# Loaded weights, factors, x and context laid out by partition in DRAM

## The chip, the cores and the metric

The kernel runs on 8 cores of one Trainium2 chip, each with its own 64 x 4 = 256 tokens and its own copy of all weights. The cores exchange nothing. The time is the device time in microseconds of the slowest core.

## The reference

Four residual blocks on `x` (32 sequences of 64 tokens, width 256, float32), with a context of the same shape:

```python
x = x + xattn(layernorm(x), ctx)          # 16 heads of 128, 4 kv heads; rms-normed q, k; rope; keys = 64 of ctx + 64 causal of x
x = x + layernorm(x) @ sum_r(factors[r]) / sqrt(8) + bias                     # 8 factors of 256 x 256
x = x + mla(layernorm(x), ctx, seg_id)    # low rank: q 96, kv 64; 16 heads; a window of 9 keys around seg_id
x = x + (silu(gate) * (h @ W_up.T)) @ W_down.T                                # width 1024
#   h = rmsnorm(x, ln2_w); gate = h @ W_in.T + mod * (h @ A) @ B
#   mod = 0.1 * tanh(attention(rmsnorm(x, ln1_w)) @ A)
```

The weights of the first block: `wq` 256 x 2048, `wk`, `wv`, `wk_ctx`, `wv_ctx` 256 x 512, `wo` 2048 x 256. Of the last: `W_in`, `W_up` 1024 x 256, `W_down` 256 x 1024.

## The kernel before, in words

Each core holds its 256 tokens as two tiles of 128 partitions (TT = 2) and the width of 256 as two chunks of 128 (CK = 2). All weights come to SBUF once and stay; nearly all loads are issued by SyncE (SP), in the order in which they stand in the function `_(sp)` (L268 to L325). Its first 21 loads wait for nothing: x, the transposed context `cT`, `wk_ctx`, `wk`, a table `first` (masks, cosines and sines, norm weights), the first quarter of `wq` (g = 0), `wv_ctx`, `wv`, the three other quarters of `wq`, the four quarters of `wo`, then the small ones `key_w`, `wkv`, `late` (constants of the later blocks), `wqr`, `bias` and `seg`. `key_w`, `wkv` and `late` count on one semaphore, `late_in`, so who waits for it waits for all three; the profile names the last. Behind them SP waits until the keys and values of the first block are projected, then loads `mla_q`, `mla_v` and the eight factors (the first straight into `fsum`, the others through two buffers, each added by GpSimd, L379), then `mod_w`, `w_upT`, `w_inT`, and at last `wb` and `w_downT`.

The helper `weights` (L271, L272) loads a matrix of 256 x n as "(c p) n -> p c n": partition p takes row p and row 128 + p, so one DMA of 128 partitions has 256 rows of n floats. `wq` is taken by columns, so a quarter has 256 rows of 512 floats out of rows of 2048. `wo`, taken by 512 rows, gives 512 rows of 256 floats. `mla_q`, `mla_v` and `mod_w` are laid by partition already: one row for each of 128 partitions.

The first block multiplies in split precision: a weight is read raw, ScalarE (L517) or VectorE (L955) writes its high part, VectorE (L938) the low part, and TensorE makes three matmuls of them (L111 to L113). ScalarE's order of these high parts is wk, wq 0, wv, wq 1. TensorE runs a list of projections of 128 tokens by 512 columns (`CHUNKS`): context keys, keys of x, queries g = 0, g = 1, g = 2, then the second tile's context keys (L1289), and behind these `fold_key_weights` (L1406), which waits for `late_in`. Each engine runs its own list in order, so what stands behind L1406 on TensorE waits with it.

Of the kernel before, what the change touches and what calls it, by code (L numbers as in the profile page):

```python
# [115 lines left out]
def program(nc, dram):  # L116
    with ExitStack() as ctx:  # L117
# [3 lines left out]
        s = {n: ctx.enter_context(nc.semaphore(n)) for n in SEMAPHORES}  # L121
# [146 lines left out]

        @block.sync
        def _(sp):  # L270
            def weights(dst, src, sem):  # L271
                sp.dma_start(dst, dram[src].rearrange("(c p) n -> p c n", p=P)).then_inc(sem, 16)  # L272

            sp.dma_start(xres[:], dram["x"].rearrange("(t p) d -> p t d", p=P)).then_inc(s["x_in"], 16)
            weights(cT[:], "ctxT", s["ctx_in"])
            weights(wkc[:], "wk_ctx", s["ctx_in"])
            weights(wks_raw[:], "wk", s["ks_in"])
            sp.dma_start(first[:], dram["first"]).then_inc(s["tables_in"], 16)

            def query_weights(g):  # L280
                sp.dma_start(wq_raw[:, g], dram["wq"][:, g * QW:(g + 1) * QW].rearrange("(c p) n -> p c n", p=P)
                             ).then_inc(s[f"wq_in{g}"], 16)

            query_weights(0)
            weights(wvc[:], "wv_ctx", s["vc_in"])
            weights(wvs_raw[:], "wv", s["vs_in"])
            for g in range(1, G):
                query_weights(g)
            for g in range(G):
                sp.dma_start(wo[:, g * HPG:(g + 1) * HPG],  # L290
                             dram["wo"][g * QW:(g + 1) * QW, :].rearrange("(h p) n -> p h n", p=P)).then_inc(s[f"wo_in{g}"], 16)
            sp.dma_start(key_w[:], dram["key_w"]).then_inc(s["late_in"], 16)
            weights(wkv[:, :, 0:KC], "wkvc", s["late_in"])
            sp.dma_start(late[:], dram["late"]).then_inc(s["late_in"], 16)
            sp.dma_start(wqr_raw[:], dram["wqr"].rearrange("k (h r) -> k h r", h=H)).then_inc(s["wqr_in"], 16)
            sp.dma_start(bias[:], dram["ffn_bias"].partition_broadcast(P)).then_inc(s["seg_in"], 16)
            sp.dma_start(seg_i[:], dram["seg"]).then_inc(s["seg_in"], 16)

            sp.wait_ge(s["chunk_ready"], KEYS_END)
            sp.wait_ge(s["v_ready"], 4)  # L300
            sp.dma_start(mla_q[:], dram["mla_q"]).then_inc(s["mla_q_in"], 16)
            sp.dma_start(mla_v[:], dram["mla_v"]).then_inc(s["mla_v_in"], 16)
            for r in range(RANK):
                if r >= 2:

                    sp.wait_ge(s["fadd_done"], max(1, r - 2))
                dst = fsum[:] if r == 0 else fac[:, r % 2]
                sp.dma_start(dst, dram["factors"][r].rearrange("(c p) n -> p c n", p=P)).then_inc(s[f"fac_in{r % 2}"], 16)

            sp.wait_ge(s["job_ready"], 9)  # L310
            sp.dma_start(mod_w[:], dram["mod_w"]).then_inc(s["mod_in"], 16)
            sp.wait_ge(s["chunk_ready"], NC)
            weights(wg_raw[:, CK:2 * CK], "w_upT", s["wg_in"])
            weights(wg_raw[:, 0:CK], "w_inT", s["wg_in"])

            sp.wait_ge(s["wmul_done"], 1)
            for k in range(3):
                sp.dma_start(wb[32 * k:32 * k + RA, :], dram["wb"]).then_inc(s["wb_in"], 16)

            sp.dma_start(wd_raw[:], dram["w_downT"].rearrange("(f p) n -> p f n", p=P)).then_inc(s["wd_in"], 16)  # L320
            for t in range(TT):
                sp.wait_ge(of("x_done", t), 4)
                sp.dma_start(dram["out"][t * P:(t + 1) * P, :], xres[:, t]).then_inc(s["stored"], 16)
            sp.wait_ge(s["stored"], 16 * TT)
# [1540 lines left out]
def layout(inputs):  # L1865

    a = {}
    for n in ("wq", "wk", "wv", "wo", "wk_ctx", "wv_ctx"):
        a[n] = inputs["L0_xattn_" + n]
    a["factors"], a["ffn_bias"] = inputs["L0_ffn_factors"], inputs["L0_ffn_bias"]  # L1870
    w = {n: np.asarray(inputs["L1_xattn_W_" + n]) for n in ("kvc", "dq", "uq", "qr", "uk", "kr", "uv", "o")}
    def by_partition(x):

        return x.reshape(-1, P, x.shape[1]).transpose(1, 0, 2).reshape(P, -1)

    f = {n: np.asarray(inputs["L1_ffn_" + n]) for n in ("ln1_w", "ln2_w", "Wq", "Wk", "Wv", "Wo", "A", "B", "W_in_base", "W_up_base", "W_down")}
    norms = np.stack([f["ln1_w"], f["ln2_w"]]).reshape(2, CK, P).transpose(2, 0, 1).reshape(P, -1)
    c = tables()
    late = dict(wdq=by_partition(w["dq"]), wa=by_partition(f["A"]), cos_k=c["cos_k"], sin_k=c["sin_k"], key_no=c["key_no"],
                same_head=c["same_head"], small=np.concatenate([norms, c["quarter"]], 1))  # L1880
    nw = [np.asarray(inputs[f"L0_xattn_{n}_norm_w"]) for n in ("q", "k")]
    a.update(ident=c["ident"],
             first=np.concatenate([c["masks"], c["cos_t"], c["sin_t"]] + [np.tile(w, (P, 1)) for w in nw] + [nw[1][:, None]], 1),
             late=np.concatenate([late[n] for n in LATE], 1),
             key_w=np.concatenate([w["kvc"].T, w["kr"]], 1), wkvc=w["kvc"], wqr=w["qr"],
             mla_q=np.concatenate([by_partition(w["uq"].T), by_partition(w["uk"].T)], 1),
             mla_v=np.concatenate([by_partition(w["uv"].T), by_partition(w["o"])], 1),
             mod_w=np.concatenate([by_partition(x) for x in (f["Wq"].T, f["Wk"].T, f["Wo"], f["Wv"])], 1),
             wb=f["B"], w_inT=f["W_in_base"].T, w_upT=f["W_up_base"].T, w_downT=f["W_down"].T)
    shared = {"in_" + k: np.ascontiguousarray(v) for k, v in a.items()}  # L1890
    x = np.asarray(inputs["x"]).reshape(CORES, TOK, D)
    ctx = np.asarray(inputs["ctx_2048"]).reshape(CORES, TOK, D)
    seg = np.asarray(inputs["itok_BxS_0_1023"]).reshape(CORES, TT, P)
    return [dict(shared, in_x=np.ascontiguousarray(x[k]), in_ctxT=np.ascontiguousarray(ctx[k].T),
                 in_seg=np.ascontiguousarray(seg[k].T)) for k in range(CORES)]


# [8 lines left out]
```

## Time and profile before

| | before |
|---|---|
| median of 3 runs, us | 178.21 (178.2 to 179.89) |
| the profiled execution, us | 178.04 |
| its span on the slowest core (6), us | 176.2 |
| spans of cores 0 to 7, us | 172.6, 175.7, 175.6, 173.1, 175.6, 174.1, 176.2, 174.1 |
| busy share of PE, DVE, ACT, POOL on core 6 | 86%, 59%, 56%, 51% |
| DMA on core 6 | 10608 packets, 19.03 MB, mean 108 GB/s |
| of them on SP's queue | 10448 packets, 18.76 MB |
| granted TensorE clock, mean of core 6 | 0.998 |

How to read it: the span goes from the first to the last instruction of a core; the time of an execution lies a little above the span of its slowest core. Every core has times of its own from its own start. Engines are PE (TensorE matmuls), PEld (its weight loads), DVE (VectorE), ACT (ScalarE), POOL (GpSimd) and SP. A DMA of 128 partitions is spread over the core's 16 DMA engines; a packet is one row that one of them moves. The busy share of the DMA engines can come out a little over 1 in a short stretch, as packets are put down to the stretch in which they start.

### The profile page before, as it was taken

To read this page: it belongs to the slowest core of one execution; us is meant where nothing else is said; L and a number is where in the kernel's file an instruction comes from. 1 tells how busy PE (TensorE), PEld (TensorE's weight loads), DVE (VectorE), ACT (ScalarE), POOL (GpSimd) and SP (SyncE) were. 2 spreads that over 40 slices of the span, in tenths; PEclk is the share of its full clock that TensorE was granted. 3 is DMA by queue.
4 is the path that set the end of the run, shared out by engine and by line. 5 is a ranking of instruction groups with operands and counts; after the bars stand their busy time and mean duration, and the time that the engine had idled before them with its cause. 6 is when DMAs were issued, how large, how long until landed. Compare 5 with 4: busy or idle time off the path is not lost. (4 is left out here: it accounts for less than half of the span.)

```text
span 176.2 us, 3262 instructions; the slowest of 8 cores (172.6 to 176.2 us)
## 1 busy us (share of the span) xinstructions
PE 151.2 (86%) x1090; PEld 116.4 (66%) x1090; DVE 104.3 (59%) x230; ACT 98.8 (56%) x309; POOL 90.1 (51%) x96
## 2 busy tenths in 40 slices
PE   0376977797998999999989986998999989978993
PEld 0123554484986976999868754776877767766892
DVE  1634679899679654525415479149656532869760
ACT  2126593799597588566426673444772467336320
POOL 1243346765798939777406997549443560052000
PEclk9999999999999999999999999999999999999999
DMA  5799999319982111249854000000000000000010
GB/s 153 207 241 265 326 304 254 100 33 372 279 331 87 55 45 59 60 138 306 334 118 165 4 2 0 4 2 0 4 0 0 4 0 0 4 0 0 0 33 32
DMA packets 10608, 19.03 MB, mean 108 GB/s; under 512 B 1040, under 2 KB 7376, under 8 KB 10208
## 3 DMA queue, kind: packets, MB, share of 16 engines
q1 hardware_dynamic: 10448, 18.76, 34.5%
q8 instruction: 9, 0.15, 0.3%
q10 hardware_dynamic: 144, 0.07, 0.1%
q14 instruction: 7, 0.06, 0.1%
HBM read 18.56 MB, written 0.26 MB: 107 GB/s over the span
## 5 line engine op out<-in xcount | busy, mean ns | idle before, releaser
L372 POOL TENSOR_TENSOR prob<-prob,s_inv 128x512 f32<-128x512 f32 x16 | 17.1, 1066 | 22.2 <-DVE s_inv L1012 19.6
L351 POOL TENSOR_TENSOR rs<-ms,minus_half 128x4 f32<-128x4 f32 x12 | 14.1, 1178 | 10.5 <-DVE ms L945 10.0
L359 POOL TENSOR_TENSOR qr<-qc,qs 128x512 f32<-128x512 f32 x10 | 12.7, 1269 | 6.9 <-DVE qs L979 6.9
L615 ACT ACTIVATE probT<-t_ps 128x512 f32<-128x512 f32 x16 | 9.5, 596 | 11.0 <-PE t_ps L1371 10.9
L1397 PE MATMUL out_ps<-wo,att 128*128 128x256 f32 x64 | 15.2, 381 | 0.0
L566 ACT ACTIVATE sq<-q_ps 128x128 f32<-128x128 f32 x48 | 12.6, 283 | 3.9 <-PE q_ps L113 3.5
L1397 PEld LDWEIGHTS out_ps<-wo,att 128*128 128x128 f32 x64 | 11.5, 190 | 1.6 <-issue 0.4
L602 ACT ACTIVATE prob<-s_ps,s_bias 128x128 f32<-128x128 f32 x32 | 11.3, 376 | 1.2 <-DVE s_bias L987 1.1
L396 POOL TENSOR_TENSOR qf<-qc,qs 128x256 f32<-128x256 f32 x8 | 6.0, 752 | 10.8 <-DVE qs L1070 10.8
L1371 PE MATMUL t_ps<-ident,prob 128*128 128x128 f32 x64 | 9.9, 277 | 1.9 <-POOL prob L372 1.9
L566 ACT ACTIVATION_READ_ACCUMULATOR sq<-q_ps 128x1 f32 x48 | 10.3, 215 | 0.0
L415 POOL TENSOR_TENSOR wg_lo<-wg_raw,wg_hi 128x512 fp32r<-128x512 f32 x8 | 10.2, 1271 | 0.0
L977 DVE TENSOR_TENSOR qc<-qn,cos_w 128x512 f32<-128x512 f32 x10 | 9.3, 932 | 0.9 <-POOL qr L359 0.9
L379 POOL TENSOR_TENSOR fsum<-fsum,fac 128x512 f32<-128x512 f32 x7 | 9.0, 1285 | 1.7 <-DMA fac<-in_factors 1.7
L1371 PEld LDWEIGHTS t_ps<-ident,prob 128*128 128x128 f32 x64 | 7.4, 140 | 3.6 <-POOL prob L372 2.3
L968 DVE TENSOR_TENSOR qn<-q_ps,rs 128x512 f32<-128x512 f32 x12 | 8.2, 685 | 2.5 <-POOL rs L351 1.5
L111 PE MATMUL q_ps<-wq_hi,xT_lo 128*128 128x512 f32 x16 | 7.4, 462 | 2.5 <-DVE wq_lo L938 1.4
L609 ACT ACTIVATE prob<-sq 128x512 f32<-128x512 f32 x8 | 5.0, 631 | 7.0 <-DVE sq L1004 6.9
L1358 PE MATMUL s_ps<-keysT,qT 128*128 128x128 f32 x64 | 8.5, 276 | 0.2 <-ACT prob L602 0.2
L1358 PEld LDWEIGHTS s_ps<-keysT,qT 128*128 128x128 f32 x64 | 8.1, 191 | 0.7 <-issue 0.4
L1010 DVE TENSOR_REDUCE s_sum<-prob 128x8 f32<-128x512 f32 x8 | 5.5, 685 | 5.0 <-ACT prob L609 5.0
L1383 PE MATMUL o_ps<-probT,vals 128*128 128x256 f32 x32 | 8.4, 385 | 0.0
(244 smaller groups left out, 427.8 us busy)
## 6 DMA issues: line engine op xcount, KB each, us to landing
mla_v<-in_mla_v SPq DMA_DIRECT2D x1, 2560.0 KB, 15.0
wq_raw<-in_wq SPq DMA_DIRECT2D x4, 512.0 KB, 15.0
wo<-in_wo SPq DMA_DIRECT2D x4, 512.0 KB, 16.3
fac<-in_factors SPq DMA_DIRECT2D x7, 256.0 KB, 2.7
mla_q<-in_mla_q SPq DMA_DIRECT2D x1, 1280.0 KB, 7.1
mod_w<-in_mod_w SPq DMA_DIRECT2D x1, 1024.0 KB, 8.3
wg_raw<-in_w_upT SPq DMA_DIRECT2D x1, 1024.0 KB, 10.3
wg_raw<-in_w_inT SPq DMA_DIRECT2D x1, 1024.0 KB, 12.4
```

The costliest lines, as they stand in the source:

```text
L351: pool.tensor_tensor(rs[:, j % 2], ms[:, j % 2], minus_half[:, 0:G], ALU.pow).then_inc(s["rs_done"], 1)
L359: pool.tensor_tensor(qr[:, n % 2], qc[:], qs[:], ALU.add).then_inc(s["radd_done"], 1)
L372: pool.tensor_tensor(p, p, along(s_inv[:, v % 2, 0:blocks], 2, 512 // blocks), ALU.mult).then_inc(s["pn_done"], 1)
L379: pool.tensor_tensor(fsum[:], fsum[:], fac[:, r % 2], ALU.add).then_inc(s["fadd_done"], 1)
L415: pool.tensor_tensor(wg_lo[:, row, cols], wg_raw[:, row, cols], wg_hi[:, row, cols].bitcast(F32), ALU.subtract).then_inc(s["wglo_done"], 1)
L566: last = act.activation(sq[:, g], q_ps[j % 2][:, g * HD:(g + 1) * HD], ACT.Square, accum_out=ss[:, j % 2, g:g + 1])
L602: last = act.activation(prob[:, b, k * P:(k + 1) * P], s_ps[:, k * P:(k + 1) * P], ACT.Exp, bias=s_bias[:, b, k:k + 1], accum_out=s_sum[:, ...
L615: act.activation(probT[:, v % 2], t_ps[:], ACT.Copy).then_inc(s["pt_done"], 1)
L977: dve.tensor_tensor(qc[:], qn[:, j % 2], along(cos_w[:, k], 1, G), ALU.mult)
L1358: pe.matmul(s_ps[:, k * P:(k + 1) * P], qT[:, b, q, 2 * h:2 * h + 2].rearrange("p h t -> p (h t)"), keysT[:, SPT * t + q, g], start=k == 0 ...
L1371: last = pe.transpose(t_ps[:, k * P:(k + 1) * P], prob[:, v % 2, k * P:(k + 1) * P], ident[:])
L1397: last = pe.matmul(out_ps[:, t * D:(t + 1) * D], att0[:, u % 2, h], wo[:, g * HPG + h], start=g == 0 and h == 0, stop=g == G - 1 and h == ...
```

## The change

The host lays out the matrices that the core loads in pieces so that what a partition takes is contiguous in DRAM (`by_partition` in `layout`): row p then holds all chunks of partition p one behind the other. `wq` becomes four such arrays for its quarters, `wo` four, the factors eight. The loads become one row for each partition: x, ctxT and each factor 2 KB instead of two of 1 KB; wk_ctx, wk, wv_ctx, wv and each quarter of wq 4 KB instead of two of 2 KB; each quarter of wo 4 KB instead of four of 1 KB; w_upT and w_inT 8 KB instead of two of 4 KB; w_downT 8 KB instead of eight of 1 KB. `wkvc` is laid by partition too, but its destination keeps a stride, so its pieces of 256 B stay. The bytes, the destinations in SBUF, the order of the DMAs and all instructions of the other engines are the same. The layout is made on the host ahead of the run.

```diff
@@ -268,18 +268,21 @@
 
         @block.sync
         def _(sp):
+            def rows(dst, src, sem):
+
+                sp.dma_start(dst.rearrange("p c n -> p (c n)"), src).then_inc(sem, 16)
+
             def weights(dst, src, sem):
-                sp.dma_start(dst, dram[src].rearrange("(c p) n -> p c n", p=P)).then_inc(sem, 16)
-
-            sp.dma_start(xres[:], dram["x"].rearrange("(t p) d -> p t d", p=P)).then_inc(s["x_in"], 16)
+                rows(dst, dram[src], sem)
+
+            weights(xres[:], "x", s["x_in"])
             weights(cT[:], "ctxT", s["ctx_in"])
             weights(wkc[:], "wk_ctx", s["ctx_in"])
             weights(wks_raw[:], "wk", s["ks_in"])
             sp.dma_start(first[:], dram["first"]).then_inc(s["tables_in"], 16)
 
             def query_weights(g):
-                sp.dma_start(wq_raw[:, g], dram["wq"][:, g * QW:(g + 1) * QW].rearrange("(c p) n -> p c n", p=P)
-                             ).then_inc(s[f"wq_in{g}"], 16)
+                rows(wq_raw[:, g], dram["wq"][g], s[f"wq_in{g}"])
 
             query_weights(0)
             weights(wvc[:], "wv_ctx", s["vc_in"])
@@ -287,10 +290,9 @@
             for g in range(1, G):
                 query_weights(g)
             for g in range(G):
-                sp.dma_start(wo[:, g * HPG:(g + 1) * HPG],
-                             dram["wo"][g * QW:(g + 1) * QW, :].rearrange("(h p) n -> p h n", p=P)).then_inc(s[f"wo_in{g}"], 16)
+                rows(wo[:, g * HPG:(g + 1) * HPG], dram["wo"][g], s[f"wo_in{g}"])
             sp.dma_start(key_w[:], dram["key_w"]).then_inc(s["late_in"], 16)
-            weights(wkv[:, :, 0:KC], "wkvc", s["late_in"])
+            sp.dma_start(wkv[:, :, 0:KC], dram["wkvc"].rearrange("p (c n) -> p c n", c=CK)).then_inc(s["late_in"], 16)
             sp.dma_start(late[:], dram["late"]).then_inc(s["late_in"], 16)
             sp.dma_start(wqr_raw[:], dram["wqr"].rearrange("k (h r) -> k h r", h=H)).then_inc(s["wqr_in"], 16)
             sp.dma_start(bias[:], dram["ffn_bias"].partition_broadcast(P)).then_inc(s["seg_in"], 16)
@@ -304,8 +306,7 @@
                 if r >= 2:
 
                     sp.wait_ge(s["fadd_done"], max(1, r - 2))
-                dst = fsum[:] if r == 0 else fac[:, r % 2]
-                sp.dma_start(dst, dram["factors"][r].rearrange("(c p) n -> p c n", p=P)).then_inc(s[f"fac_in{r % 2}"], 16)
+                rows(fsum[:] if r == 0 else fac[:, r % 2], dram["factors"][r], s[f"fac_in{r % 2}"])
 
             sp.wait_ge(s["job_ready"], 9)
             sp.dma_start(mod_w[:], dram["mod_w"]).then_inc(s["mod_in"], 16)
@@ -317,7 +318,7 @@
             for k in range(3):
                 sp.dma_start(wb[32 * k:32 * k + RA, :], dram["wb"]).then_inc(s["wb_in"], 16)
 
-            sp.dma_start(wd_raw[:], dram["w_downT"].rearrange("(f p) n -> p f n", p=P)).then_inc(s["wd_in"], 16)
+            weights(wd_raw[:], "w_downT", s["wd_in"])
             for t in range(TT):
                 sp.wait_ge(of("x_done", t), 4)
                 sp.dma_start(dram["out"][t * P:(t + 1) * P, :], xres[:, t]).then_inc(s["stored"], 16)
@@ -1865,14 +1866,17 @@
 def layout(inputs):
 
     a = {}
-    for n in ("wq", "wk", "wv", "wo", "wk_ctx", "wv_ctx"):
-        a[n] = inputs["L0_xattn_" + n]
-    a["factors"], a["ffn_bias"] = inputs["L0_ffn_factors"], inputs["L0_ffn_bias"]
+    def by_partition(x):
+
+        return x.reshape(-1, P, x.shape[1]).transpose(1, 0, 2).reshape(P, -1)
+
+    x0 = {n: np.asarray(inputs["L0_xattn_" + n]) for n in ("wq", "wk", "wv", "wo", "wk_ctx", "wv_ctx")}
+    for n in ("wk", "wv", "wk_ctx", "wv_ctx"):
+        a[n] = by_partition(x0[n])
+    a["wq"] = np.stack([by_partition(x0["wq"][:, g * QW:(g + 1) * QW]) for g in range(G)])
+    a["wo"] = np.stack([by_partition(x0["wo"][g * QW:(g + 1) * QW]) for g in range(G)])
+    a["factors"], a["ffn_bias"] = np.stack([by_partition(x) for x in np.asarray(inputs["L0_ffn_factors"])]), inputs["L0_ffn_bias"]
     w = {n: np.asarray(inputs["L1_xattn_W_" + n]) for n in ("kvc", "dq", "uq", "qr", "uk", "kr", "uv", "o")}
-    def by_partition(x):
-
-        return x.reshape(-1, P, x.shape[1]).transpose(1, 0, 2).reshape(P, -1)
-
     f = {n: np.asarray(inputs["L1_ffn_" + n]) for n in ("ln1_w", "ln2_w", "Wq", "Wk", "Wv", "Wo", "A", "B", "W_in_base", "W_up_base", "W_down")}
     norms = np.stack([f["ln1_w"], f["ln2_w"]]).reshape(2, CK, P).transpose(2, 0, 1).reshape(P, -1)
     c = tables()
@@ -1882,16 +1886,17 @@
     a.update(ident=c["ident"],
              first=np.concatenate([c["masks"], c["cos_t"], c["sin_t"]] + [np.tile(w, (P, 1)) for w in nw] + [nw[1][:, None]], 1),
              late=np.concatenate([late[n] for n in LATE], 1),
-             key_w=np.concatenate([w["kvc"].T, w["kr"]], 1), wkvc=w["kvc"], wqr=w["qr"],
+             key_w=np.concatenate([w["kvc"].T, w["kr"]], 1), wkvc=by_partition(w["kvc"]), wqr=w["qr"],
              mla_q=np.concatenate([by_partition(w["uq"].T), by_partition(w["uk"].T)], 1),
              mla_v=np.concatenate([by_partition(w["uv"].T), by_partition(w["o"])], 1),
              mod_w=np.concatenate([by_partition(x) for x in (f["Wq"].T, f["Wk"].T, f["Wo"], f["Wv"])], 1),
-             wb=f["B"], w_inT=f["W_in_base"].T, w_upT=f["W_up_base"].T, w_downT=f["W_down"].T)
+             wb=f["B"], w_inT=by_partition(f["W_in_base"].T), w_upT=by_partition(f["W_up_base"].T),
+             w_downT=by_partition(f["W_down"].T))
     shared = {"in_" + k: np.ascontiguousarray(v) for k, v in a.items()}
     x = np.asarray(inputs["x"]).reshape(CORES, TOK, D)
     ctx = np.asarray(inputs["ctx_2048"]).reshape(CORES, TOK, D)
     seg = np.asarray(inputs["itok_BxS_0_1023"]).reshape(CORES, TT, P)
-    return [dict(shared, in_x=np.ascontiguousarray(x[k]), in_ctxT=np.ascontiguousarray(ctx[k].T),
+    return [dict(shared, in_x=np.ascontiguousarray(by_partition(x[k])), in_ctxT=np.ascontiguousarray(by_partition(ctx[k].T)),
                  in_seg=np.ascontiguousarray(seg[k].T)) for k in range(CORES)]
 
 
```

## Rows read from the trace of the kernel before

**Rows 1.** Cores: span, mean granted TensorE clock.

```profile
core 0: 172.6 us, clock 1.000
...
core 6: 176.2 us, clock 0.998
core 7: 174.1 us, clock 0.990
```

**Rows 2.** Waits of core 6: engine, line, released by: us in total, times, longest.

```profile
ACT wq_hi L517 <- DMA wq_raw<-in_wq: 4.6, 2, 3.1
...
POOL fsum L379 <- DMA fac<-in_factors: 1.7, 2, 1.3
PEld n_ps L1406 <- DMA late<-in_late: 1.6, 1, 1.6
```

**Rows 3.** Timeline of core 6: start, us, instruction [idle before, its releaser].

```profile
20.82 1.06 ACT L517 ACTIVATE wq_hi<-wq_raw 128x1024 fp32r<-128x1024 f32 x1 [1.50 <-DMA wq_raw<-in_wq]
...
21.91 1.23 DVE L938 TENSOR_TENSOR wq_lo<-wq_raw,wq_hi 128x1024 fp32r<-128x1024 f32 x1 [0.73 <-ACT wq_hi L517]
...
23.29 0.47 PE L111 MATMUL q_ps<-wq_hi,xT_lo 128*128 128x512 f32 x1 [1.45 <-DVE wq_lo L938]
...
31.11 1.98 PE L1289 MATMUL q_ps<-wkc,cT 128*128 128x512 f32 x4 [0.65 <-DVE qn L968]
33.85 0.66 PE L1406 MATMUL n_ps<-key_w 64*128 64x64 f32 x4 [0.76 <-DMA late<-in_late]
```

**Rows 4.** The same projection and L1406 on core 0.

```profile
19.60 0.48 PE L111 MATMUL q_ps<-wq_hi,xT_lo 128*128 128x512 f32 x1
...
30.00 0.66 PE L1406 MATMUL n_ps<-key_w 64*128 64x64 f32 x4 [0.59 <-DMA late<-in_late]
```

**Rows 5.** The same on core 7.

```profile
19.94 0.47 PE L111 MATMUL q_ps<-wq_hi,xT_lo 128*128 128x512 f32 x1 [0.24 <-DVE wq_lo L938]
...
31.13 0.66 PE L1406 MATMUL n_ps<-key_w 64*128 64x64 f32 x4 [1.38 <-DMA late<-in_late]
```

**Rows 6.** Windows: core 6, last two rows core 7; at a row's end DMA share, GB/s.

```profile
4.40:8.80 4.40, 1.37 (x5) 0.63 (x5) 2.72 (x10) 0.77 (x2) 1.24 (x2) 1.00 0.73 207
8.80:17.60 8.80, 6.26 (x13) 2.85 (x14) 3.70 (x6) 3.94 (x17) 3.50 (x7) 1.00 0.96 253
17.60:26.40 8.80, 7.35 (x31) 4.91 (x30) 6.19 (x11) 6.91 (x23) 3.32 (x4) 1.00 1.00 314
...
44.00:48.00 4.00, 3.78 (x36) 3.73 (x37) 2.40 (x4) 1.99 (x10) 3.28 (x4) 1.00 1.02 282
79.00:82.00 3.00, 3.00 (x22) 2.73 (x22) 1.75 (x6) 1.63 (x6) 2.56 (x3) 1.00 0.95 264
...
8.80:17.60 8.80, 7.22 (x19) 3.34 (x17) 5.55 (x10) 6.05 (x20) 6.00 (x8) 1.00 1.03 352
17.60:26.40 8.80, 7.91 (x37) 5.96 (x36) 8.51 (x15) 5.86 (x23) 3.53 (x3) 1.00 0.99 299
```

**Rows 7.** DMA of core 6 in 19:20 (wq), 83:87 (w_inT), 92:94.5 us (w_downT).

```profile
DMA packets 208, 0.40 MB, mean 404 GB/s; under 512 B 11, under 2 KB 11, under 8 KB 208
...
q1 hardware_dynamic: 208, 0.40, 104.0%
...
DMA packets 425, 1.65 MB, mean 414 GB/s; under 512 B 21, under 2 KB 21, under 8 KB 425
...
q1 hardware_dynamic: 425, 1.65, 101.2%
...
DMA packets 856, 0.86 MB, mean 346 GB/s; under 512 B 12, under 2 KB 856, under 8 KB 856
...
q1 hardware_dynamic: 856, 0.86, 99.6%
```

**Rows 8.** Lines L517, L730: ns min/median/max of one, first and last start.

```profile
L517 ACT ACTIVATE wd_hi<-wd_raw x4: 621/624/637, 130.7 to 145.6; 128x512 fp32r<-128x512 f32 x4
...
L730 ACT ACTIVATE wg_hi<-wg_raw x4: 1047/1048/1066, 93.9 to 105.0; 128x1024 fp32r<-128x1024 f32 x4
```

More of the change, by code:

```diff
@@ L1867, in layout @@
     a = {}
-    for n in ("wq", "wk", "wv", "wo", "wk_ctx", "wv_ctx"):
-        a[n] = inputs["L0_xattn_" + n]
-    a["factors"], a["ffn_bias"] = inputs["L0_ffn_factors"], inputs["L0_ffn_bias"]
-    w = {n: np.asarray(inputs["L1_xattn_W_" + n]) for n in ("kvc", "dq", "uq", "qr", "uk", "kr", "uv", "o")}
     def by_partition(x):
         return x.reshape(-1, P, x.shape[1]).transpose(1, 0, 2).reshape(P, -1)
+    x0 = {n: np.asarray(inputs["L0_xattn_" + n]) for n in ("wq", "wk", "wv", "wo", "wk_ctx", "wv_ctx")}
[4 more added lines that the diff above has]
+    a["factors"], a["ffn_bias"] = np.stack([by_partition(x) for x in np.asarray(inputs["L0_ffn_factors"])]), inputs["L0_ffn_bias"]
+    w = {n: np.asarray(inputs["L1_xattn_W_" + n]) for n in ("kvc", "dq", "uq", "qr", "uk", "kr", "uv", "o")}
     f = {n: np.asarray(inputs["L1_ffn_" + n]) for n in ("ln1_w", "ln2_w", "Wq", "Wk", "Wv", "Wo", "A", "B", "W_in_base", "W_up_base", "W_down")}
```

## The prediction

> **What bounds the kernel now.** I read the spans of the cores first, because the time is that of the slowest: 176.2 us on core 6, but 172.6 on core 0 and 174.1 on core 7 [rows 1]. All run the same program, so I looked for what differs early. The list of waits of core 6 has two DMAs near its head, the query weights (4.6 us in two waits of ScalarE) and `late` (the last wait of TensorE on a load, 1.6 us) [rows 2]. Then I followed the timeline of core 6. The second wq group is waited for until 20.82 us; its high part takes 1.06 us on ScalarE, its low part 1.23 us on VectorE, and the first projection with it starts at 23.29 us. 7.82 us on, at 31.11, the L1289 projection starts, released by VectorE and not by a load; it takes 1.98 us, to 33.09. TensorE's next instruction, L1406, starts only at 33.85, when `late` has landed [rows 3]. On core 0 that projection starts at 19.60 and L1406 at 30.00; on core 7 at 19.94 and 31.13 [rows 4, 5].
>
> The reader is to see two differences here. From the start of L1406 to the end of the span core 6 has 176.2 - 33.85 = 142.35 us, core 0 142.6, core 7 142.97 [rows 1, 3, 4, 5]. So what comes after L1406 costs every core the same within 0.6 us, and the 3.6 us between the slowest and the fastest core are made before 34 us, by loads. And L1406 is held by two things at once: by the projections (free at 33.09 on core 6) and by `late` (0.76 us more). A gain in one of them alone is worth less than it seems.
>
> Then the table by stretches [rows 6]. From 8.8 to 17.6 us core 6 keeps its DMA engines busy (0.96) yet gets 253 GB/s, while core 7, its neighbour, gets 352: they seem to compete for the memory. Before that, from 4.4 to 8.8, core 6 gets 207 GB/s with its engines busy 0.73 of the time, and here neither the row nor the issue explains the rest.
>
> **The change, part by part.** No instruction moves on any engine; each changed DMA stays in its place in SP's queue and moves the same bytes, in half, a quarter or an eighth of the rows. So nothing is added but the price of longer rows, and no wait. What a row costs is read where a core's DMA engines run undisturbed, as rate over busy share [rows 7]: 1 KB rows (w_downT) 346/0.996 = 347 GB/s, 2 KB rows (wq) 404/1.040 = 388, 4 KB rows (w_inT) 414/1.012 = 409. For 4 KB on one of 16 engines (65536 B over the rate) that is 189, 169 and 160 ns.
>
> Up to the second wq group six transfers of 512 KB go from 2 to 4 KB rows (wk_ctx, wk, wv_ctx, wv, two of wq): each is 32 KB per engine, so 48 units of 4 KB together, x 9 ns = 0.43 us. x and ctxT go from 1 to 2 KB: 8 units x 20 ns = 0.16 us. Sum 0.59 us. From there to `late`, which stands behind them in the queue, two more wq groups give 16 x 9 ns = 0.14 us and the four of wo, from 1 to 4 KB, 32 units x 29 ns = 0.93 us: 1.66 us in all. wkvc keeps its 256 B pieces, as its destination is strided; it costs nothing and gives nothing.
>
> The page DMA: Bandwidth & Descriptors of the Trainium skill (Why small descriptors are slow) puts the fixed overhead at about 3 cycles of 32 B for a packet: 4 KB would be 140, 134 or 131 cycles with rows of 1, 2 or 4 KB. By that the saving to the second wq group would be an estimated 2%, less than half of what these rows show; the sum here goes by the rows.
>
> These are prices with no neighbour. In 8.8 to 17.6 core 6 runs at 253 of the 388 GB/s of its rows, so about two thirds of the time is the engines' own work and the rest is waiting that row length need not touch. Lower bound: none of the saving arrives, since the neighbour sets the rate (20 KB rows of mla_v get 282 GB/s in a disturbed stretch and 8 KB rows of mod_w 264, no more than the 253 of 2 KB rows by much [rows 6]). Upper bound on this term: all of it and the stalls too (second rival). I take three quarters of it, between two thirds and all: 0.45 us to the second wq group, 1.2 us to `late`. Then the projections free TensorE at 33.09 - 0.45 = 32.64 and `late` lands at 33.85 - 1.2 = 32.65: L1406 starts 1.2 us sooner, the wait in front of it gone. The 142 us behind it, alike on all cores, carry this to the end.
>
> The later loads: a factor's 256 KB is 16 units of 1 KB rows per engine instead of 8 of 2 KB, 4 x 20 ns = 0.08 us of each, and GpSimd's waits for them (1.7 us on core 6 [rows 2]) lie behind L1406, where core 6 takes no longer than the others. At nothing also w_upT, w_inT and w_downT: their first use is at 93.9 and 130.7 us [rows 8], when the loads that run before 87 us [rows 7] or follow them are over, and what hides them is the attention between. Without that cover w_downT alone would show 1 MB at 347 against 409 GB/s, 0.5 us.
>
> **Sum.** Span 176.2 - 1.2 = 175.0. The profiled execution took 178.04, 1.84 more than its span, and the median of the runs is 0.17 above it: 175.0 + 1.84 + 0.17 = 177.0 us.
>
> **Rivals.** *No change.* If the two cores of a pair share one limit, longer rows only make each wait longer at the memory. For it: at 8.8 to 17.6 the pair's sum is 253 + 352 = 605 GB/s with rows of 1 and 2 KB [rows 6], and the disturbed stretches with rows of 8 and 20 KB are hardly faster for one core. Against: core 7 runs there near its own price. It leaves 0 to 0.4 us of gain: 178.0. The HBM Reference of the Trainium skill (Specifications) says the two cores of a domain share its bandwidth and each gets about 358 GB/s when both stream. By that rule the row length could not matter in such a stretch; the trace agrees that there is a limit, but at 605 GB/s for two.
>
> *Larger gain.* The stalls themselves shrink with the number of rows. For it: 27% idle engines at 4.4 to 8.8, where 4.4 us move 0.91 MB that would take 2.35 us at 388 GB/s, so up to 2 us are to be had there, and a queue of half as many entries may be fed better. Against: with 8 and 20 KB rows disturbed stretches stall as much. Core 6 would become like core 7 or core 0: 174.1 or 172.6 of span [rows 1] is 2.1 to 3.6 us less, and as the neighbours gain too, I price it at 2.5: 175.7.
>
> *Slower.* The neighbour takes the gain. Its undisturbed rate rises from 388 to 409; if 605 is fixed, core 6 falls in 8.8 to 17.6 from 253 to about 605 - 409 = 196 where the other now runs free, and wo, which so far slows the neighbour to 1 KB rows, no longer does. Core 6 then misses up to 57 GB/s x 8.8 us = 0.5 MB, 1.5 us at its later 314 GB/s, and its second wq group comes about 2 us later, less the neighbour's earlier end: 180.2. It decides as soon as core 6 loses more than 0.45 us of rows' saving, 0.14 MB. Against: the neighbours got to 17 us first and then gave way (314 to core 6, 299 to core 7 from 17.6 on [rows 6]), so the shares even out.
>
> **How the numbers follow.** About 1% (1.8 us) is what a measurement can tell from no change. The forecast, gains of 0.5 to 1.9 us, has 0.44, with 0.05 of it beyond 1%. The larger gain has 0.26, all beyond 1%. No change has 0.20. Slower has 0.10, of which 0.08 beyond 1%. Faster 0.31, same 0.44 - 0.05 + 0.20 + 0.02 = 0.61, slower 0.08. The forecast's own range is 176.3 to 177.7; with the larger gain down to 174.8 and no change up to 178.9 no more than 2 in 10 is left out, most of it the slower case.
>
> **What would show it.** Packets on SP's queue fall by about half. On the slowest core the second wq group's high part starts about 0.45 us sooner than 20.82, the wait of L1406 for `late` shrinks to about nothing, and its start moves from 33.85 to about 32.65; 142 to 143 us follow it as before. If 4.4 to 8.8 us shows clearly more than 207 GB/s, the larger gain holds; if the slow cores' rate at 8.8 to 17.6 falls below 253 while the neighbours' rises over 352, the slower one. I am wrong in kind if the span and L1406 no longer move together.

## The result and the profile after

The changed kernel took 176.39 us (median of 6 runs, 175.46 to 177.25), the kernel before beside it 178.92 (6 runs, 178.2 to 179.89). The ratio is 0.9864 with a 95% interval of 0.9818 to 0.9910: 1.4% faster, about 2.4 us. The profiled execution took 176.25 us. Executions in which one die ran longer at a lower clock are left out of the ratios, here and below.

The cores come first again, as in [rows 1] (span, mean granted TensorE clock):

```profile
core 0: 174.3 us, clock 0.998
core 1: 174.4 us, clock 1.000
core 2: 174.2 us, clock 0.998
core 3: 174.0 us, clock 0.997
core 4: 173.1 us, clock 1.000
core 5: 173.6 us, clock 1.000
core 6: 173.0 us, clock 0.999
core 7: 173.6 us, clock 1.000
```

This is the most telling view. The longest span fell from 176.2 to 174.4 us, by 1.8. The mean of the eight spans fell only from 174.6 to 173.8, by 0.85. Core 6, the slowest before, is now the fastest (173.0); core 0, the fastest before with 172.6, became slower by 1.7 us. The four cores that were slow before (1, 2, 4, 6) are 1.3 to 3.2 us shorter, the four that led (0, 3, 5, 7) between 0.5 us shorter and 1.7 longer. So about half of the gain is a shorter span on average, and the other half is evening out between the cores.

The windows of the head show where. Core 6, then the last two rows core 7; at a row's end the granted clock, the DMA share and GB/s, as in [rows 6]:

```profile
4.40:8.80 4.40, 1.37 (x5) 0.63 (x5) 2.53 (x9) 0.77 (x2) 1.25 (x2) 1.00 0.80 229
8.80:17.60 8.80, 7.59 (x16) 3.33 (x17) 4.32 (x8) 5.33 (x19) 4.76 (x8) 1.00 0.98 322
17.60:26.40 8.80, 8.15 (x37) 5.75 (x36) 7.96 (x13) 6.69 (x24) 2.95 (x4) 1.00 0.99 340
...
8.80:17.60 8.80, 6.18 (x17) 2.83 (x16) 4.73 (x10) 5.36 (x20) 4.24 (x8) 1.00 0.96 323
17.60:26.40 8.80, 8.16 (x37) 5.93 (x36) 8.24 (x13) 6.54 (x23) 3.11 (x3) 1.00 1.00 333
```

From 8.8 to 17.6 us core 6 went from 253 to 322 GB/s and core 7 from 352 to 323: the pair's sum rose by 40 GB/s (605 to 645), and the two now share it evenly. From 4.4 to 8.8 core 6 got 229 in place of 207.

The DMA view of the slowest core after, core 1, in which the packets on SP's queue (q1) are 5456 in place of 10448 with the same bytes:

```profile
DMA packets 5616, 19.03 MB, mean 109 GB/s; under 512 B 1040, under 2 KB 1744, under 8 KB 4832
## 3 DMA queue, kind: packets, MB, share of 16 engines
q1 hardware_dynamic: 5456, 18.76, 34.3%
```

The timeline of that core, to be read against [rows 3] (line numbers are one higher in the changed kernel):

```profile
14.72 1.06 ACT L518 ACTIVATE wq_hi<-wq_raw 128x1024 fp32r<-128x1024 f32 x1 [4.06 <-DMA wq_raw<-in_wq]
...
18.86 1.07 ACT L518 ACTIVATE wq_hi<-wq_raw 128x1024 fp32r<-128x1024 f32 x1
...
20.76 1.22 DVE L939 TENSOR_TENSOR wq_lo<-wq_raw,wq_hi 128x1024 fp32r<-128x1024 f32 x1
...
22.13 0.47 PE L111 MATMUL q_ps<-wq_hi,xT_lo 128*128 128x512 f32 x1 [0.55 <-DVE wq_lo L939]
...
29.95 1.98 PE L1290 MATMUL q_ps<-wkc,cT 128*128 128x512 f32 x4 [0.67 <-DVE qn L969]
...
31.87 0.66 PE L1407 MATMUL n_ps<-key_w 64*128 64x64 f32 x4
```

The second wq group's high part starts at 18.86 us on the slowest core, where it was 20.82; nothing waits for its DMA there any more, ScalarE was still busy with the one before. The projection with it starts at 22.13 (23.29), so 1.16 of these 1.96 us reach TensorE: VectorE takes up the low part only 0.83 us after the high part's end, where it was 0.03. L1290 starts still 7.82 us after that, and the key_w projections (L1407) follow it with no wait for `late`. From L1407 to the end of the span there are 174.4 - 31.87 = 142.5 us, about as before (142.35). ScalarE's longest wait for a load is now the one for the first wq group, 4.06 us; e8 below shows that bringing it sooner does not bring the second group sooner. The core that was slowest, core 6, in the same view:

```profile
18.09 1.06 ACT L518 ACTIVATE wq_hi<-wq_raw 128x1024 fp32r<-128x1024 f32 x1 [0.48 <-DMA wq_raw<-in_wq]
...
20.75 0.47 PE L111 MATMUL q_ps<-wq_hi,xT_lo 128*128 128x512 f32 x1
...
30.48 0.66 PE L1407 MATMUL n_ps<-key_w 64*128 64x64 f32 x4
```

And of its list of waits the lines that answer to [rows 2]; one for `late` is not in it any more:

```profile
ACT wq_hi L518 <- DMA wq_raw<-in_wq: 2.4, 2, 1.9
POOL fsum L380 <- DMA fac<-in_factors: 2.1, 1, 2.1
```

### The profile page after: what moved, and what is told of

Same layout as the page of the kernel before. It is cut to its first block and busy times, and to the rows that moved or that the text cites. A ratio compares the mean times of both kernels' runs of the same rounds, so it can differ in the third digit from the quotient of the medians.

```text
span 174.4 us, 3262 instructions; the slowest of 8 cores (173.0 to 174.4 us)
## 1 busy us (share of the span) xinstructions
PE 151.3 (87%) x1090; PEld 116.3 (67%) x1090; DVE 104.1 (60%) x230; ACT 98.7 (57%) x309; POOL 89.5 (51%) x96
## 3 DMA queue, kind: packets, MB, share of 16 engines
q1 hardware_dynamic: 5456, 18.76, 34.3%
## 5 line engine op out<-in xcount | busy, mean ns | idle before, releaser
L1069 DVE TENSOR_TENSOR qc<-q_ps,late 128x256 f32<-128x256 f32 x8 | 3.4, 422 | 8.4 <-ACT qf L679 8.4
```

## The experiments

The theory after the result was that fewer and longer rows of the early loads bring the head forward on all cores. The rival was that the place of the pieces in DRAM matters, whatever the rows' length, because it evens out the pairs. All ratios are against the kernel before beside them, with 95% intervals. e1 to e4 ran on one chip, e5 to e8 and e9 to e11 in two groups on another.

**The same pieces at other places (e1), and the early tensors alone (e2).** In e1 each tensor of the change lies by partition, but with a gap between its pieces, so the rows of 1 and 2 KB and their number (10448) stay:

```diff
-                sp.dma_start(dst.rearrange("p c n -> p (c n)"), src).then_inc(sem, 16)
+                sp.dma_start(dst, src[:, :, 0:dst.shape[2]]).then_inc(sem, 16)
...
+        return np.concatenate([pieces, np.zeros((P, pieces.shape[1], 64), np.float32)], 2)
```

> Everything is laid by partition as in the change, but a gap of 256 B stands between a partition's pieces, so that the rows keep their old lengths (1, 2 and 4 KB) and their old number (10448 packets on the queue of SP). If the number of rows is what counts (theory R), this is as slow as the kernel before, 178.5 to 179, with uneven pairs (one core of a pair at 370 to 390 GB/s and the other at 230 to 240 in 8.8 to 13.2 us). If the order of the bytes in DRAM is what counts (theory L), it is as fast as the change, 176 to 177, with even pairs (300 to 325 GB/s each).

Measured: 177.85 us, ratio 0.9946 (0.9917 to 0.9975). Its profiled execution took 821 us and tells nothing; e7 below is the same kernel. Rows as short and as many as before, and yet some 0.5% of gain, between the two theories: the place alone gives a part.

e2 is the change for x, the context, wk_ctx, wk, wv_ctx, wv and wq only (and wkvc, whose pieces stay 256 B); wo, the factors and the MLP's weights stay as before. Against the change:

```diff
-            weights(wg_raw[:, CK:2 * CK], "w_upT", s["wg_in"])
+            sp.dma_start(wg_raw[:, CK:2 * CK], dram["w_upT"].rearrange("(c p) n -> p c n", p=P)).then_inc(s["wg_in"], 16)
...
-    a["wo"] = np.stack([by_partition(x0["wo"][g * QW:(g + 1) * QW]) for g in range(G)])
+    a["wo"] = x0["wo"]
```

> Only x, the context, wk_ctx, wk, wv_ctx, wv and wq get the long rows; wo, the factors and the last block's weights keep the old ones. If the gain comes from the loads up to the second wq group, the projections run as in the change (the second context projection starts at 28.5 to 30 us) and nearly all the gain is here: 176.4 to 177.2, with a wait for late in front of the key fold of 0 to 0.8 us, as the old wo costs 0.9 us more of the engines' time. If wo carries half of the gain, 177.5 to 178.3.

Measured: 176.69 us, ratio 0.9879 (0.9836 to 0.9923). So the gain sits, as far as can be told, in the loads up to the fourth wq group.

**What the prediction hung its larger term on (e3, e4).** e3 is the kernel before with wo alone in the new layout (rows of 4 KB for 1 KB, the dearest rows of the head by their price):

```diff
-                sp.dma_start(wo[:, g * HPG:(g + 1) * HPG],
-                             dram["wo"][g * QW:(g + 1) * QW, :].rearrange("(h p) n -> p h n", p=P)).then_inc(s[f"wo_in{g}"], 16)
+                sp.dma_start(wo[:, g * HPG:(g + 1) * HPG].rearrange("p c n -> p (c n)"), dram["wo"][g]).then_inc(s[f"wo_in{g}"], 16)
```

> Only wo gets long rows (512 instead of 2048). The projections cannot come sooner, so at most the 0.76 us of the wait for late are won: 178.1 to 178.9 if before is 178.9. If a neighbour with long rows takes bandwidth from the slower core of its pair, the second wq group comes later than 20.8 us and the time is above 179.

Measured: 178.29 us, ratio 0.9981 (0.9948 to 1.0013): no gain that can be told from none. e4 is the kernel before with key_w, wkvc and `late` issued ahead of the four wo loads, which takes the wait for `late` away by another route:

```diff
-            for g in range(G):
-                sp.dma_start(wo[:, g * HPG:(g + 1) * HPG], ...
             sp.dma_start(key_w[:], dram["key_w"]).then_inc(s["late_in"], 16)
             weights(wkv[:, :, 0:KC], "wkvc", s["late_in"])
             sp.dma_start(late[:], dram["late"]).then_inc(s["late_in"], 16)
+            for g in range(G):
+                sp.dma_start(wo[:, g * HPG:(g + 1) * HPG], ...
```

> The kernel before with key_w, wkv and late (0.36 MB) issued ahead of wo instead of behind it. The wait of the key fold for late is gone, and the fold starts as soon as the projections let it, 0.6 to 0.8 us sooner. If both holds stand as the prediction has them, 178.0 to 178.4; if the wait was a shadow of something else, no change, 178.9.

Measured: 178.74 us, ratio 0.9996 (0.9962 to 1.0029). The wait is gone (core 0's L1406, timeline):

```profile
33.16 0.75 PE L1406 MATMUL n_ps<-key_w 64*128 64x64 f32 x4
```

It starts when the projections let it, at 33.16 us on the latest cores, about the 0.7 us sooner that was expected. But the time did not follow to 178.0 to 178.4: the wait for `late` was real in the trace of before and worth nothing measurable by itself (the interval leaves room for 0.4%).

**Which place (e5, e6).** Up to here "by partition" had three sides: rows of 4 KB, pieces of one partition together, and a quarter of wq in one piece. wq was the only early tensor taken out of wider rows: pieces of 2 KB, each 8 KB after the last. e5 is the kernel before with just that mended: wq as four quarters of 256 x 512, still read as "(c p) n", still in rows of 2 KB:

```diff
-                sp.dma_start(wq_raw[:, g], dram["wq"][:, g * QW:(g + 1) * QW].rearrange("(c p) n -> p c n", p=P)
+                sp.dma_start(wq_raw[:, g], dram["wq"][g].rearrange("(c p) n -> p c n", p=P)
...
+    a["wq"] = np.stack([np.ascontiguousarray(np.asarray(a["wq"])[:, g * QW:(g + 1) * QW]) for g in range(G)])
```

> The kernel before, with one edit: wq lies in DRAM as four quarters of 256 x 512, one for each group, so that the 2 KB pieces of a group follow each other without the 8 KB pitch of the whole matrix. Rows stay 2 KB (10448 packets on SP's queue), all other tensors lie as before. Theory 'pitch' (pieces of 2 KB taken out of 8 KB rows are what makes one core of a pair slow from the first wq group on): from 8.8 to 13.2 us all cores move 285 to 330 GB/s in place of about 235 and 380, and the time falls by 0.4 to 0.7%, as with the short rows by partition (ratio 0.993 to 0.997). Theory 'layout by partition' (the order of the pieces of every tensor, the contexts' weights wvc and wvs too, makes it): the pairs stay uneven by over 100 GB/s and the ratio is 0.998 to 1.002.

Measured: 177.19 us, ratio 0.9908 (0.9869 to 0.9947), a larger gain than either theory had. e6 goes the other way: the changed kernel, its rows of 4 KB kept, but wq's taken 16 KB apart:

```diff
-                rows(wq_raw[:, g], dram["wq"][g], s[f"wq_in{g}"])
+                rows(wq_raw[:, g], dram["wq"][:, g], s[f"wq_in{g}"])
...
-    a["wq"] = np.stack([by_partition(x0["wq"][:, g * QW:(g + 1) * QW]) for g in range(G)])
+    a["wq"] = np.stack([by_partition(x0["wq"][:, g * QW:(g + 1) * QW]) for g in range(G)], 1)
```

> The changed kernel, with one edit: wq lies as partition, group, 4 KB, so that a group's rows of 4 KB are taken at a pitch of 16 KB in place of one behind the other. 5456 packets on SP's queue as in the change. Theory 'pitch': the pairs come apart again from 8.8 to 13.2 us (two cores of a pair differ by over 100 GB/s), and of the 1.4% about 0.5 is lost (ratio 0.989 to 0.994). Theory 'layout by partition': the pairs stay even (differences under 40 GB/s) and the ratio is that of the change, 0.984 to 0.989.

Measured: 177.86 us, ratio 0.9950 (0.9913 to 0.9987), more lost than expected. The windows of 8.8 to 13.2 and 13.2 to 17.6 us tell the two theories apart; in each fence first core 6, then core 7, GB/s at the end. Before:

```profile
8.80:13.20 4.40, 3.44 (x5) 1.22 (x5) 1.67 (x3) 1.06 (x1) 1.75 (x3) 1.00 0.97 239
13.20:17.60 4.40, 2.82 (x9) 1.63 (x10) 2.03 (x5) 2.88 (x16) 1.75 (x5) 1.00 0.95 266
...
8.80:13.20 4.40, 2.82 (x6) 0.98 (x5) 2.11 (x5) 1.91 (x2) 2.13 (x4) 1.00 1.04 381
13.20:17.60 4.40, 4.40 (x15) 2.36 (x13) 3.44 (x6) 4.14 (x19) 3.88 (x5) 1.00 1.02 323
```

e5, same rows of 2 KB, no pitch:

```profile
8.80:13.20 4.40, 3.59 (x5) 1.04 (x4) 1.71 (x3) 1.06 (x1) 1.66 (x2) 1.00 1.03 325
13.20:17.60 4.40, 4.40 (x10) 2.81 (x10) 2.30 (x6) 3.83 (x18) 2.70 (x7) 1.00 0.99 326
...
8.80:13.20 4.40, 3.12 (x7) 1.25 (x6) 2.37 (x5) 1.06 (x1) 1.30 (x3) 1.00 0.99 308
13.20:17.60 4.40, 3.09 (x10) 1.47 (x9) 1.78 (x5) 3.64 (x18) 2.16 (x6) 1.00 1.01 317
```

e6, rows of 4 KB at a pitch:

```profile
8.80:13.20 4.40, 3.19 (x5) 0.97 (x4) 1.82 (x3) 1.81 (x2) 1.98 (x4) 1.00 1.00 375
13.20:17.60 4.40, 4.40 (x15) 2.45 (x13) 3.44 (x7) 3.42 (x18) 3.99 (x6) 1.00 0.97 250
...
8.80:13.20 4.40, 4.21 (x9) 1.67 (x8) 2.58 (x5) 1.14 (x2) 2.10 (x5) 1.00 0.99 216
13.20:17.60 4.40, 0.77 (x4) 0.35 (x3) 1.31 (x2) 3.15 (x17) 1.35 (x4) 1.00 0.96 286
```

With the pitch the two cores of a pair stand at 239 and 381, or at 375 and 216 GB/s; without it at 325 and 308. The DMA share is close to 1 in all of these rows, also on the core that gets 216, so here a busy DMA engine says nothing of what it moves. The other pairs do the same (table below). In these rates row length has no part: e5 is even with the short rows, e6 uneven with the long ones. Which of the two cores gets ahead is not fixed: core 7 in before, core 6 in e6.

**The short rows once more (e7), and wq alone (e9, e10).** e7 is e1's kernel again.

> The same kernel as e1_short_rows (all tensors of the change by partition, with 256 B between the pieces, so rows of 1 and 2 KB stay), for a profile of an undisturbed execution. Theory 'two parts' (even pairs, and fewer and longer rows, each give a part): pairs even from 8.8 to 13.2 us, the second group of wq splits on the slowest core between 18.9 us (the change) and 20.8 us (before), ratio 0.992 to 0.998. Theory 'rows alone': it splits at 20.4 us or later on the slowest core, ratio 0.998 to 1.002.

Measured: 177.60 us, ratio 0.9933 (0.9901 to 0.9964), pairs even. So e1's gain, too, goes with the pitch: its gaps left wq's pieces 256 B apart, not 6 KB. e9 is the changed kernel unaltered, beside e10 and e11, and e10 the kernel before with only wq in the layout of the change:

```diff
-                sp.dma_start(wq_raw[:, g], dram["wq"][:, g * QW:(g + 1) * QW].rearrange("(c p) n -> p c n", p=P)
-                             ).then_inc(s[f"wq_in{g}"], 16)
+                sp.dma_start(wq_raw[:, g].rearrange("p c n -> p (c n)"), dram["wq"][g]).then_inc(s[f"wq_in{g}"], 16)
```

> The changed kernel once more, unaltered, beside the others of this call. If its gain holds from chip to chip: ratio 0.982 to 0.990. If the smaller gains of e2 (0.9879) and e8 (0.9909) are this chip's: 0.988 to 0.992.

> The kernel before, with wq alone laid out by group and partition as in the change: rows of 4 KB one behind the other; all other tensors in rows of 1 and 2 KB as before. Theory 'wq carries it' (its pitch drove the pairs apart, and its 2 MB are the largest part of what lands before the last split of a query group): pairs even from 8.8 to 13.2 us, and nearly the whole of the gain, ratio 0.986 to 0.992. Rival 'every early tensor gives its share' (x, context, wk_ctx, wk, wv_ctx and wv with their 2 MB give as much by longer rows): ratio 0.992 to 0.996.

Measured: e9 176.81 us, ratio 0.9881 (0.9833 to 0.9930); e10 177.02 us, ratio 0.9885 (0.9840 to 0.9931). e9 lies in both of its expected ranges and decides nothing between them. wq alone gives the whole gain within what these intervals can tell; what the change does to x, the context, wk_ctx, wk, wv_ctx, wv, wo, the factors and the MLP's weights is not seen in the time. The windows of e10 (core 6, then core 7):

```profile
8.80:13.20 4.40, 3.69 (x4) 1.08 (x4) 1.27 (x2) 1.06 (x1) 1.66 (x2) 1.00 0.94 310
13.20:17.60 4.40, 4.30 (x8) 2.85 (x9) 2.38 (x7) 3.45 (x18) 2.41 (x6) 1.00 0.99 340
...
8.80:13.20 4.40, 4.34 (x8) 1.62 (x9) 2.51 (x5) 1.06 (x1) 1.21 (x4) 1.00 0.99 317
13.20:17.60 4.40, 3.09 (x10) 1.44 (x9) 2.16 (x4) 4.27 (x18) 2.69 (x5) 1.00 0.99 332
```

All of it in one table, from the windows and timelines of all eight cores of each profile. "Gap" is the smallest and the largest difference between the two cores of a pair from 8.8 to 13.2 us, "pair" the mean sum of a pair from 13.2 to 17.6; then the start of the second wq group's high part and that of the key_w projections (L1406 or its like), as mean and latest of eight cores. A pair is cores 0 and 1, 2 and 3, and so on. "Spans" is not from the profiles but averaged over the executions that the ratios compare (63 of before, beside e1 to e11, and 6 to 12 of each other kernel): the mean span of the eight cores, and how far the longest lies above it. In e6 core 1 ran at a granted clock of 0.50 from 17.6 to 22.0 us; without it the latest key_w start is 32.40.

| kernel | wq: row, pitch | gap, GB/s | pair, GB/s | wq 2nd, us | key_w, us | spans, us | ratio |
|---|---|---|---|---|---|---|---|
| before | 2 KB, 8 KB | 133 to 158 | 583 | 18.59, 20.82 | 32.04, 33.85 | 174.95, 2.02 | 1 |
| e3, wo long | 2 KB, 8 KB | 132 to 154 | 578 | 18.64, 21.29 | 31.59, 33.62 | 174.69, 2.03 | 0.9981 |
| e6, change with pitch | 4 KB, 16 KB | 158 to 196 | 570 | 18.90, 20.15 | 31.57, 34.38 | 174.61, 1.39 | 0.9950 |
| e7, all short | 2 KB, 2.25 KB | 5 to 16 | 650 | 19.15, 19.77 | 32.04, 32.46 | 174.83, 0.93 | 0.9933 |
| e5, wq quarters | 2 KB, none | 10 to 26 | 651 | 18.74, 19.66 | 31.61, 32.67 | 174.37, 1.11 | 0.9908 |
| e10, wq alone | 4 KB, none | 7 to 20 | 665 | 18.26, 18.71 | 31.30, 32.11 | 174.26, 0.92 | 0.9885 |
| the change | 4 KB, none | 8 to 18 | 651 | 18.11, 18.86 | 30.79, 31.87 | 173.66, 0.99 | 0.9864 |
| the change, e9 | 4 KB, none | 2 to 9 | 668 | 18.28, 19.15 | 31.20, 32.45 | 173.88, 1.22 | 0.9881 |

One step can be read down the columns. Taking the pitch away (before to e5) leaves the mean start of the second wq group where it was (18.59 and 18.74), but brings the latest from 20.82 to 19.66, and the longest span from 2.0 to 1.1 us above the mean: evenness, with 0.9% in time. In e7 the mean span stays (174.83 for 174.95), and nearly all of its gain is evenness. The recorded clock does not explain it: over the same executions the mean granted clock of the eight cores is 0.992 in before and 0.988 in e5.

What longer rows add is not settled. Without the pitch (e5 to e10) they bring 0.2% in time, and the intervals of the two ratios (0.9869 to 0.9947 and 0.9840 to 0.9931) overlap. The mean start falls from 18.74 to 18.26, but e5's two latest starts are cores 4 and 5, a pair that had moved only 388 GB/s from 4.4 to 8.8 us, ahead of wq, where the others moved 437 to 453; without that pair the means are 18.53 and 18.27, and the two profiles of the change differ by 0.17. With the pitch (before to e6) the long rows of all tensors bring 0.5%, an interval that leaves out 1, and the spans are less uneven than before (1.4 us in place of 2.0) although the rates in its profile are not. Nor are the other tensors shown to give nothing: the mean span is 174.26 us in e10 and 173.88 in e9.

**Can the head be made shorter still? (e8, e11)** After the change TensorE waits for wvc (wv_ctx in SBUF; wvs is wv) and ScalarE for the first wq group, so e8 and e11 let them come sooner by sending `first` (mask rows and rotary tables, 352 KB) behind wvs. e8 is the change with that, with the work on it moved back on GpSimd and VectorE:

```diff
-            sp.dma_start(first[:], dram["first"]).then_inc(s["tables_in"], 16)
             query_weights(0)
             weights(wvc[:], "wv_ctx", s["vc_in"])
             weights(wvs_raw[:], "wv", s["vs_in"])
+            sp.dma_start(first[:], dram["first"]).then_inc(s["tables_in"], 16)
...
-            rms_tables()
             chunk_rms(0)
             chunk_rms(1)
+            rms_tables()
```

> The changed kernel, with the 352 KB of first (mask rows, rotary tables) issued behind wvs in place of ahead of the first wq group; POOL makes the tables behind chunk_rms(1), those of the keys first, and DVE the masks behind rope(1). Nothing is left out. Theory 'landing of the first context bounds the head' (TensorE waits 2.4 us for wvc on the slowest core, and all to the end hangs on what follows): wvc, wq 0 and wvs land about 1.1 us sooner (352 KB at 320 GB/s), L1407 starts 0.6 to 1.1 us sooner, and the time is 0.9780 to 0.9840 of the kernel before. Rival 'the tables come late': rope(1) waits for POOL, the second half of the gain is lost or more, ratio 0.984 to 0.989 as the change, or above.

Measured: 176.95 us, ratio 0.9909 (0.9878 to 0.9940). The first wq group's high part does start sooner, at 11.40 to 13.17 us in place of 12.95 to 14.72 in the change, but the second one's does not (17.89 to 18.27 us; 17.47 to 18.86 in the change), and the gain that was expected stays out. VectorE runs without a gap from 22.0 to 26.4 us; core 2 there (VectorE is the third busy time), e8 first and the change (e9) second:

```profile
22.00:26.40 4.40, 4.32 (x19) 3.23 (x17) 4.40 (x9) 2.96 (x16) 2.90 (x3) 0.81 0.99 315
```

```profile
22.00:26.40 4.40, 4.34 (x19) 3.25 (x17) 3.92 (x7) 2.76 (x15) 2.67 (x2) 0.82 1.01 332
```

e11 moves only the tables, and leaves the masks where they were, in time that VectorE has to spare:

```diff
-            sp.dma_start(first[:], dram["first"]).then_inc(s["tables_in"], 16)
+            sp.dma_start(first[:, 0:P + SEQ], dram["first"][:, 0:P + SEQ]).then_inc(s["maskrow_in"], 16)
...
             weights(wvs_raw[:], "wv", s["vs_in"])
+            sp.dma_start(first[:, P + SEQ:], dram["first"][:, P + SEQ:]).then_inc(s["tables_in"], 16)
```

> As e8, but with less moved: of first only the rotary tables and norm weights (256 KB) are issued behind wvs; the mask rows (96 KB) come at the old place, under a semaphore of their own, and DVE makes the masks where it did. POOL makes the tables behind chunk_rms(1), those of the keys first. Nothing is left out. Theory 'DVE was the next bound in e8' (it was busy 4.4 of 4.4 us from 22.0 to 26.4 us, masks and slowed rotations in it): wq 0, wvc and wvs land 0.8 us sooner than in the change and 0.4 to 0.8 us of it reach the end, ratio 0.002 to 0.005 below e9's. Rival 'the second wq group gates' (what lies ahead of it in the queue is as much as before): ratio within 0.002 of e9's.

Measured: 177.20 us, ratio 0.9895 (0.9846 to 0.9943), beside 0.9881 of the change in the same comparison. The rival held: the second wq group, with as many bytes ahead of it as before, still starts its split at 18.20 to 19.33 us. That VectorE held e8 is thus not borne out; that all the rest hangs on the second wq group fits both runs and is not shown by an edit of its own. Neither version beats the change.

## Why the prediction was right, and where it was wrong

The time of 176.39 us lies in the range, 0.6 us below the 177.0 forecast. Of the chances, "within 1%" had twice the weight of "faster", and it came out faster by 1.4%, about twice the 0.7% of the forecast. Part of the hit is luck: the forecast was added up from a kernel before of 178.21 us, and beside the change that kernel took 178.92. And most of the gain came by a mechanism that the forecast did not have, the pitch of wq. Point by point:

- *The 142 us after the key_w projections are fixed, and the slowest core is made in the head.* This held: 142.5 us on the slowest core after, and the 1.8 us of span are the 2.0 us that L1407 starts sooner than L1406 did (31.87 for 33.85), less the 0.2 us that what follows is longer. On the other cores up to 143.5 us follow, so of the 1.25 us that the mean start gained 0.85 reached the mean span. In other profiles single cores take longer (e4, core 7: 145.2).
- *Row prices: 0.59 us, of which 0.45 to the second wq group.* **This is the step that failed in size.** On the slowest core it was 20.82 to 18.86, 1.96 us, four times the term. The mean over the eight cores moved by 18.59 - 18.11 = 0.48 us, close to the term, and the latest core gained 1.5 us more because the pairs became even. So the term was sized for a core on average, and the time is that of the latest. That the mean agrees with the term is luck and no proof of the prices: e6, with rows as long as the change's, has a mean of 18.90, later than before, and e10, with wq's rows alone lengthened, which by the prices are 16 units x 9 ns = 0.14 us, has 18.26 and the gain of the whole change.
- *"They seem to compete for the memory", and the neighbour sets the rate.* The 253 and 352 GB/s were read as what the memory gives two busy cores, and row length was taken for the only thing that the change touched. The runs put the pitch of wq in its place. The text ahead of the prediction says itself that a quarter of wq has 256 rows of 512 floats out of rows of 2048; the prediction then spoke of nothing but the length of the row, although the change removed the 8 KB pitch as well. The two kinds of core in [rows 4, 5] against [rows 3] were the sign: in before ScalarE's split of wk starts alike on all cores (9.93 to 10.62 us), and the cores come apart only with the first wq group (12.05 to 12.57 on four, 14.50 to 14.94 on four). Core 6, then core 7:

```profile
10.44 1.06 ACT L517 ACTIVATE wks_hi<-wks_raw 128x1024 fp32r<-128x1024 f32 x1 [2.35 <-DMA wks_raw<-in_wk]
14.62 1.06 ACT L517 ACTIVATE wq_hi<-wq_raw 128x1024 fp32r<-128x1024 f32 x1 [3.12 <-DMA wq_raw<-in_wq]
...
10.34 1.06 ACT L517 ACTIVATE wks_hi<-wks_raw 128x1024 fp32r<-128x1024 f32 x1 [1.66 <-DMA wks_raw<-in_wk]
12.35 1.06 ACT L517 ACTIVATE wq_hi<-wq_raw 128x1024 fp32r<-128x1024 f32 x1 [0.96 <-DMA wq_raw<-in_wq]
```

- *1.2 us at `late`, and the wait of L1406 gone.* The wait is gone and the start moved by 1.98 us on the latest core (1.25 in the mean). Of the 1.98, 1.16 are the projection in front of it, which starts sooner (29.95 for 31.11), and the rest is the wait that is gone. The price of the second had 0.93 us of wo rows in it, but wo's long rows alone (e3) and `late` sent ahead (e4) gave nothing measurable. The step that took the two holds as equally late (32.64 and 32.65) is not borne out: the projections gave far more than 0.45, and L1407 now follows them without a wait.
- *The later loads cost and give nothing.* Held, as far as can be told: e10 and e9 agree within their intervals, and of the two only e9 has the factors and the MLP's weights in the new layout.
- *The larger gain* priced a gain of 2.5 us, nearest to the measured 2.4, and had the slow core become like its neighbour, as happened, but by another mechanism: stalls that shrink with the number of rows. Against it speak e5 and e7, with as many rows as before, even pairs and 0.9% and 0.7% of gain. Core 6's window from 4.4 to 8.8 us rose from 207 to 229 GB/s only.
- *No change* rested on one limit for a pair, at 605 GB/s. No run shows it there: from 13.2 to 17.6 us a pair moves 583 with the pitch and 651 without it, with rows of 2 KB in both (before and e5). The HBM Reference of the Trainium skill (Specifications) gives about 358 GB/s for each core when both stream. The trace of the change comes near it: from 17.6 to 22.0 us cores 0 and 1 move 351 and 354 GB/s, 705 together.
- *Slower* (the neighbour takes the gain) did not come: the neighbour gave way, 352 to 323 GB/s.

What stays open: why pieces at a pitch let one core of a pair get ahead, and which one it is. No run here looked below the DMA engines. Nor is it settled what the rows' length is worth: 0.3 to 0.5% lie between e5 or e7 and the change (e9), with intervals that overlap, and 0.5% (0.1 to 0.9) between before and e6.

## What to carry to other kernels

When eight cores run one program, set the spans of all cores side by side before pricing an edit: if two cores of a pair differ, find the first transfer at which they part, and look at how its pieces lie in DRAM. Try storing a weight that is taken by column blocks block by block, whatever the length of its rows; here wq alone gave, within the intervals, all that the new layout of every tensor gave. A wait that goes away is worth no more than what the next hold allows, so try the edit that removes it alone.

## What was not expected of the hardware

The unevenness itself: with 2 KB pieces 8 KB apart the two cores of a pair got 239 and 381 GB/s with equally busy DMA engines (0.97 and 1.04), with the same pieces one behind the other 325 and 308.

A wait for a load can be followed by slow matmuls. In e2, TensorE on core 5 stood idle for 3.16 us until wvc landed; its granted clock was then 0.50 from 17.6 to 20.0 us (the 1.2 GHz level), and its two groups with wvc took 3.75 and 2.97 us, where 1.96 and 1.88 are usual at 1.00. That core set the time of that execution:

```profile
16.74 3.75 PE L1312 MATMUL s_ps<-wvc,cT 128*128 128x512 f32 x4 [3.16 <-DMA wvc<-in_wv_ctx]
20.29 2.97 PE L1312 MATMUL o_ps<-wvc,cT 128*128 128x512 f32 x4
```

```profile
17.60:20.00 2.40, 2.40 (x4) 1.01 (x3) 1.33 (x5) 2.40 (x10) 2.03 (x2) 0.50 1.01 342
```

Core 1 of e6, the core that its pair left behind (214 GB/s from 8.8 to 13.2 us), shows the same, with 0.50 granted from 17.6 to 22.0 us:

```profile
17.78 3.75 PE L1310 MATMUL s_ps<-wvc,cT 128*128 128x512 f32 x4 [3.19 <-DMA wvc<-in_wv_ctx]
21.33 3.06 PE L1310 MATMUL o_ps<-wvc,cT 128*128 128x512 f32 x4
```

It is not so each time: core 7 of e6 waited 3.63 us at the same place, stayed at 1.00 and took 1.96. Nor does it take such a wait: on core 0 of the change the projections behind an idle time of 1.10 us, from 13.46 us on, take 0.63 us each where 0.39 to 0.40 is usual, with 1.00 recorded as granted. What sets it off is not shown here.

The later profiles, e2 to e11, often show a granted clock of 0.81 from 22 to 31 us on cores 0 to 3, with the pairs uneven (e4) as well as even (e9); in the first comparison neither kernel shows it. It is told here because it moves the key_w starts of the table by some tenths, not as an effect of the change: on cores 0 to 3 of e2 the second context projection takes 2.39 us for the 1.98 of the change, and the same kernel has a mean key_w start of 30.79 us without it and 31.20 with it (e9).
